# First attention of a four-stage kernel: pair weights spread over 128 rows by DMA from a DRAM scratch instead of by matmuls

## What was changed

The weights are no longer split in a high and a low part. They are turned into 16 rows, copied to SBUF, written to a DRAM scratch, and from there eight DMA reads fill 128 rows each, 64 copies of each row of a pair. VectorE multiplies V by these rows instead of by a PSUM bank.

```diff
-            wgt_rows = sb("wgt_rows", [2 * H, T], F32R)
+            wgt_rows = sb("wgt_rows", [H, T])
+            wgt_spread = sb("wgt_spread", [P, PAIRS, T])
...
+        rows_dram = nc.dram_tensor("rows_dram", (B, H, T), F32, kind="Internal").ap()
...
                 if e == 2:
+                    for b in range(B):
+                        sp.wait_ge(s["wgt_rows_ok"], level("wgt_rows_ok", 0, b, 1))
+                        sp.dma_start(rows_dram[b], wgt_rows[:]).then_inc(rows_out, 16)
+                        sp.wait_ge(rows_out, 16 * (b + 1))
+                        for n in range(PAIRS):
+                            if b > 0:
+                                sp.wait_ge(s["vw_ok"], level("vw_ok", 0, b - 1, n + 1))
+                            sp.dma_start(wgt_spread[:, n], rows_dram[b, 2 * n:2 * n + 2, :].unsqueeze(1).broadcast_to([2, DK, T])
+                                         ).then_inc(spread_in[n], 16)
...
-                    copy(wgt_rows[:], bank[0:2 * H, :]).then_inc(s["wgt_rows_ok"], 1)
+                    if not isinstance(b, int) or b > 0:
+                        act.wait_ge(rows_out, b * 16)
+                    copy(wgt_rows[:], bank[0:H, :]).then_inc(s["wgt_rows_ok"], 1)
...
                 elif step == "spread":
-                    dve.wait_ge(s["spread"], level("spread", 0, b, n + 1))
+                    dve.wait_ge(spread_in[n], b * 16 + 16)
...
-                    v.tensor_tensor(vw[:, n], vt[:, n], bank[:], ALU.mult).then_inc(s["vw_ok"], 1)
+                    v.tensor_tensor(vw[:, n], vt[:, n], wgt_spread[:, n], ALU.mult).then_inc(s["vw_ok"], 1)
...
                 v.tensor_tensor(wgt[:], diag[:], inv[:], ALU.mult).then_inc(s["wgt_step"], 1)
-                dve.wait_ge(s["wgt_step"], level("wgt_step", 0, b, 2))
-                v.tensor_copy(wgt_parts[:, :, 0:H].bitcast(F32R), wgt[:]).then_inc(s["wgt_step"], 1)
-                dve.wait_ge(s["wgt_step"], level("wgt_step", 0, b, 3))
-                v.tensor_tensor(wgt_parts[:, :, H:2 * H].bitcast(F32R), wgt[:], wgt_parts[:, :, 0:H],
-                                ALU.subtract).then_inc(s["wgt_step"], 1)
...
-                        ins = nc.tensor.transpose(bank[0:2 * H, P * t:P * (t + 1)], wgt_parts[:, t], ident[:])
+                        ins = nc.tensor.transpose(bank[0:H, P * t:P * (t + 1)], wgt[:, t], ident[:])
...
-                elif step == "spread":
-
-                    pe.wait_ge(s["wgt_rows_ok"], level("wgt_rows_ok", 0, b, 1))
-                    mm(bank[:], pair_rows_r[:, n], wgt_rows[:], start=True, stop=True).then_inc(s["spread"], 1)
...
-                            if step in ("q", "k", "v", "turn_w", "spread", "turn_y", "turn_x"):
+                            if step in ("q", "k", "v", "turn_w", "turn_y", "turn_x"):
                                 take(proj_ps.index(step_bank(step, n)), (step, off, n))
```

More of the change, by code:

```diff
@@ L101, in build @@
         wgt = sb("wgt", [P, NT, H])
-        wgt_parts = sb("wgt_parts", [P, NT, 2 * H])
         mu = sb("mu", [P, 2])
@@ L152, in build @@
             po_raw = sb("po_raw", [P, PAIRS, P])
-            pair_rows = sb("pair_rows", [2 * H, PAIRS, P])
-            pair_rows_r = sb("pair_rows_r", [2 * H, PAIRS, P], F32R)
-            wgt_rows = sb("wgt_rows", [2 * H, T], F32R)
+            wgt_rows = sb("wgt_rows", [H, T])
+            wgt_spread = sb("wgt_spread", [P, PAIRS, T])
             w0_hi = sb("w0_hi", [P, 3, H * DK], F32R)
@@ L223, in build @@
             "w_turned": [(3, 0), (0, 0), (0, 0), (2 * NE + 1, 0)],
-            "w_hi": [(7, 0), (0, 0), (4, 0), (2 * NE + 2, 0)],
+            "w_hi": [(6, 0), (0, 0), (4, 0), (2 * NE + 2, 0)],
             "w_lo": [(3, 0), (0, 0), (6, 0), (2 * NE + 1, 0)],
@@ L243, in build @@
             "diag_ok": [(0, PAIRS), (0, 0), (0, 0), (0, 0)],
-            "wgt_step": [(0, 4), (0, 0), (0, 2 * GROUPS), (0, 0)],
+            "wgt_step": [(0, 2), (0, 0), (0, 2 * GROUPS), (0, 0)],
             "wgt_turned": [(0, 1), (0, 0), (0, GROUPS), (0, 0)],
             "wgt_rows_ok": [(0, 1), (0, 0), (0, GROUPS), (0, 0)],
-            "spread": [(0, PAIRS), (0, 0), (0, 0), (0, 0)],
             "vw_ok": [(0, PAIRS), (0, 0), (0, 0), (0, 0)],
@@ L287, in build @@
         e_in = [ctx.enter_context(nc.semaphore(f"e_in{i}")) for i in range(RAW_SLOTS)]
+        rows_out = ctx.enter_context(nc.semaphore("rows_out"))
+        spread_in = [ctx.enter_context(nc.semaphore(f"spread_in{i}")) for i in range(PAIRS)]
         def level(name, stage, b, k):
@@ L507, in build @@
         block = ctx.enter_context(nc.Block())
+        rows_dram = nc.dram_tensor("rows_dram", (B, H, T), F32, kind="Internal").ap()
         x_dram = a["L0_attn_x"].rearrange("b (t p) d -> b p t d", p=P)
         out_dram = out.rearrange("b (t p) d -> b p t d", p=P)
-        N_FIRST, N_X, N_W0, N_TURN, N_REST = 16 * 3, 16 * (B - 1), 16 * 3, 16 * 18, 16 * 9
+        N_FIRST, N_X, N_W0, N_TURN, N_REST = 16 * 3, 16 * (B - 1), 16 * 3, 16 * 17, 16 * 9
         N_QK = 16 * (9 + 6 * GROUPS)
@@ L529, in _ @@
                     sp.dma_start(sub_f[SUB * i:SUB * (i + 1), n], a[name].rearrange("(r p) k -> p r k", p=SUB)).then_inc(turn_in, 16)
-            sp.dma_start(pair_rows[:], a["pair_rows"]).then_inc(turn_in, 16)
             sp.dma_start(po_raw[:].rearrange("p c (h v) -> p (c h) v", h=2),
@@ L762, in _ @@
             act.wait_ge(turn_in, N_TURN)
-            copy(pair_rows_r[:], pair_rows[:]).then_inc(s["w_hi"], 1)
             for n, bank in enumerate(turn_banks):
@@ L1306, in attention_step @@
                 elif step == "turn_w":
-                    pe.wait_ge(s["wgt_step"], level("wgt_step", 0, b, 4))
+                    pe.wait_ge(s["wgt_step"], level("wgt_step", 0, b, 2))
                     for t in range(NT):
-                        ins = nc.tensor.transpose(bank[0:2 * H, P * t:P * (t + 1)], wgt_parts[:, t], ident[:])
+                        ins = nc.tensor.transpose(bank[0:H, P * t:P * (t + 1)], wgt[:, t], ident[:])
                     ins.then_inc(s["wgt_turned"], 1)
-                elif step == "spread":
-                    pe.wait_ge(s["wgt_rows_ok"], level("wgt_rows_ok", 0, b, 1))
-                    mm(bank[:], pair_rows_r[:, n], wgt_rows[:], start=True, stop=True).then_inc(s["spread"], 1)
                 elif step == "turn_y":
@@ L1332, in wait_read @@
                 name, k = {"q": ("q_ok", n + 1), "k": ("k_ok", n + 1), "v": ("v_ok", n + 1),
-                           "turn_w": ("wgt_rows_ok", 1), "spread": ("vw_ok", n + 1), "turn_y": ("y_copied", 1),
+                           "turn_w": ("wgt_rows_ok", 1), "turn_y": ("y_copied", 1),
                            "turn_x": ("xt_lo_ok", 1)}[step]
@@ L1342, in attention_turn @@
                 else:
-                    last = {0: ("turn_w", -2, 0), 1: ("spread", -2, PAIRS - 1)}
+                    last = {0: ("turn_w", -2, 0), 1: ("turn_y", -3, 0)}
                     if b == B:
@@ L1368, in attention_turn @@
                             elif u == 1 and isinstance(b, int) and b == 0:
+                                pe.wait_ge(s["w_hi"], 5)
+                            elif u == 2 and isinstance(b, int) and b == 0:
                                 pe.wait_ge(s["w_hi"], 6)
-                            elif u == 2 and isinstance(b, int) and b == 0:
-                                pe.wait_ge(s["w_hi"], 7)
                             elif u < 2 and (not isinstance(b, int) or b > 0):
```

## The program it belongs to

```python
def _L0_attn_ref(x, P_q, P_k, P_v, P_o):
    Q = jnp.einsum('bmd,hdk->bhmk', x, P_q)
    K = jnp.einsum('bmd,hdk->bhmk', x, P_k)
    V = jnp.einsum('bmd,hdv->bhmv', x, P_v)
    logits = jnp.einsum('bhmk,bhnk->bhmn', Q, K) * math.sqrt(D_K)
    logits = jnp.where(causal[None, None], logits, -jnp.inf)
    key_weights = jax.nn.softmax(logits, axis=-1)
    o = jnp.einsum('bhmm,bhmv->bhmv', key_weights, V)
    return jnp.einsum('bhmv,hdv->bmd', o, P_o)

x = x + _layernorm(_L0_attn_ref(_layernorm(x), ...))   # the stage of the change
x = x + _layernorm(_L0_ffn_ref(_layernorm(x), ...))
x = x + _layernorm(_L1_attn_ref(_layernorm(x), ...))
x = x + _layernorm(_L1_ffn_ref(_layernorm(x), ...))
```

## Where the time went without the edit

| what | value |
|---|---|
| median of 3 runs (lowest, highest) | 1655.65 us (1653.09, 1657.77) |
| the profiled execution: time, span | 1643.52 us, 1641.7 us |
| TensorE busy in the span | 1459.5 us (89%) |
| VectorE, ScalarE, GpSimd busy | 1038.8, 856.7, 562.6 us |
| 356 to 425 us, about one turn of the first stage: TensorE, VectorE, ScalarE, GpSimd busy | 63.88, 49.30, 44.63, 40.14 us of 69 |
| the same stretch: granted TensorE clock, share of full speed | 0.98 |
| first stage | from the start to about 596 us |
| last setup transfer issued on the DMA queue | 80.11 us |

### One profiled run, no edit

The page is one execution under the profiler, slowest core; times in us unless marked ns, Lnnn a source line. Parts: engine busy times, 40 slices in busy tenths (PEclk is TensorE's granted clock), DMA queues, the critical chain, the costliest instruction groups (busy, mean ns, idle before and its releaser), DMA issues.

```text
span 1641.7 us, 32507 instructions
## 1 busy us (share of the span) xinstructions
PE 1459.5 (89%) x11178; PEld 871.2 (53%) x11178; DVE 1038.8 (63%) x2269; ACT 856.7 (52%) x1995; POOL 562.6 (34%) x737
## 2 busy tenths in 40 slices
PE   5889999999999868688999999998986999999997
PEld 3444444444444336355555555555545777777775
DVE  4766867668676649646556565565525677667665
ACT  4666666566666522145445454444544545555553
POOL 2655656556565514000000000000001555555555
PEclk9999999999999969559768787787877999999999
DMA  7100000000000000000000000000001000000000
GB/s 143 25 1 1 1 0 0 0 0 0 0 0 1 1 20 1 1 2 4 2 3 3 3 3 3 3 3 3 3 2 50 1 8 6 2 5 6 6 7 13
DMA packets 40258, 13.77 MB, mean 8 GB/s; under 512 B 23440, under 2 KB 39836, under 8 KB 40148
## 3 DMA queue, kind: packets, MB, share of 16 engines
q1 hardware_dynamic: 40148, 12.27, 3.3%
HBM read 9.64 MB, written 2.10 MB: 7 GB/s over the span
## 4 chain that ended last, share of the span: by engine, by line
PE 50%; issue 17%; DVE 16%; POOL 9%; ACT 4%; SPq 1%; DMA 1%; POOLq 0%; ACTq 0%; DVEq 0%
POOL act_lo L687 7%; PE proj_ps L1482 6%; PE proj_ps L1285 6%; PE unit_ps L1379 5%; PE unit_ps L1525 4%; PE proj_ps L1327 4%; PE proj_ps L1287 3%; PE proj_ps L1286 3%; PE unit_ps L1521 3%; DVE negmax L1051 2%; ACT probs L749 2%; DVE negmax L1166 2%; DVE delta L966 2%; PE score_ps L1525 2%; DVE qa L1130 1%
## 5 line engine op out<-in xcount | busy, mean ns | idle before, releaser
L629 POOL TENSOR_TENSOR on_diag<-probs,ident 128x256 f32<-128x256 f32 x256 | 186.7, 729 | 208.0 <-ACT probs L749 205.7
L749 ACT ACTIVATE probs<-unit_ps,negmax 128x128 f32<-128x128 f32 (+3 forms) x352 | 183.7, 533 | 77.0 <-DVE negmax L1051 75.9
L1166 DVE TENSOR_REDUCE negmax<-unit_ps 128x2 f32<-128x768 f32 (+3 forms) x160 | 132.3, 847 | 135.2 <-PE unit_ps L1525 135.2
L687 POOL TENSOR_TENSOR act_lo<-act_s,act_hi 128x512 fp32r<-128x512 f32 x128 | 164.1, 1289 | 144.7 <-ACT act_hi L884 144.5
L851 ACT ACTIVATE pt<-unit_ps 128x256 f32<-128x256 f32 (+1 forms) x192 | 114.4, 632 | 132.4 <-PE unit_ps L1525 129.9
L1051 DVE TENSOR_REDUCE negmax<-unit_ps 128x2 f32<-128x256 f32 (+3 forms) x176 | 141.8, 818 | 55.7 <-PE unit_ps L1379 50.5
L1379 PE MATMUL unit_ps<-k_all,q_all 64*128 64x128 f32 (+3 forms) x704 | 147.5, 497 | 0.0
L1238 DVE TENSOR_TENSOR act_f<-silu,unit_ps 128x512 f32<-128x512 f32 x144 | 97.5, 685 | 76.3 <-ACT silu L900 72.1
L1521 PE MATMUL unit_ps<-sub_bf 32*128 32x96 bf16 (+3 forms) x2816 | 114.7, 218 | 34.7 <-DVE qa L1130 26.3
L612 POOL TENSOR_TENSOR prstd<-pvar,power 128x4 f32<-128x4 f32 x32 | 32.3, 1009 | 329.3 <-DVE pvar L934 328.6
L900 ACT ACTIVATE silu<-unit_ps 128x512 f32<-128x512 f32 x144 | 85.2, 597 | 110.9 <-PE unit_ps L1287 104.4
(11 more groups left out here) (231 smaller groups left out, 3325.1 us busy)
## 6 DMA issues: line engine op xcount, KB each, us to landing
x<-in_L_attn_x SPq DMA_DIRECT2D x8, 256.0 KB, 4.6
out<-x SPq DMA_DIRECT2D x8, 256.0 KB, 2.3
qa<-negmax_rows SPq DMA_DIRECT2D x64, 8.0 KB
w_raw<-in_L_attn_P_q SPq DMA_DIRECT2D x1, 512.0 KB, 5.4
w_raw<-in_L_attn_P_k SPq DMA_DIRECT2D x1, 512.0 KB, 7.3
w_raw<-in_L_attn_P_v SPq DMA_DIRECT2D x1, 512.0 KB, 7.6
po_raw<-in_L_attn_P_o SPq DMA_DIRECT2D x1, 512.0 KB, 4.4
e_raw<-in_L_ffn_Wg SPq DMA_DIRECT2D x4, 128.0 KB, 2.3
```

The source lines that it names most:

```text
L629: nc.gpsimd.tensor_tensor(on_diag[:, u % 2], probs[:, u % NU, :, P * t:P * (t + 1)], ident[:].unsqueeze(1).broadcast_to([P, 2, P]), ALU.mu ...
L687: nc.gpsimd.tensor_tensor(act_lo[:, n % NA, i], (act_s if n else act_f)[:, i], act_hi[:, n % NA, i].bitcast(F32), ALU.subtract).then_inc(s ...
L749: nc.scalar.activation(probs[:, u % NU, i, 0:w], score_units[u % NU][:, i, 0:w], ACT.Exp, bias=negmax[:, t, 2 * c + i:2 * c + i + 1], accu ...
L1166: v.tensor_reduce(negmax[:, t, GH * g + 2 * pair:GH * g + 2 * pair + 2], fill_ps(2 * (SLOTS * g + u))[:, :, at:at + P * (t + 1)], AX_X, AL ...
```

## Timing with the edit

Slower: a run takes 1.8% more time than it did.

The changed kernel takes 1682.33 us (median of 4 runs, 1675.19 to 1691.46); the kernel before, timed beside it, took 1655.45 us. The ratio is 1.018 (95% interval 1.0124 to 1.0236): slower by 1.2 to 2.4%, where 1630 us was forecast. The profiled execution has a span of 1674.5 us, against 1641.7 us before.

What follows compares the result with a forecast made beforehand. The prediction took TensorE to set the pace in the first attention; 22 us from removed matmuls and waits plus 4 us after the last batch made 26 us. It forecast 1630 us, 1612 to 1647 us in 8 of 10 cases.

Steps and rivals of the forecast that it cites:

- TensorE sets the pace: First attention: TensorE busy 63.88 of 69 us; removing matmuls and waits gives at most about 45 us, about half counted: 22.
- The first read lands 4.6 us after the write: Each batch: copy, write and first read take 7.5 us, to about 372.8; VectorE stalls about 1 us, partly absorbed.
- The later products come some 6 us apart: Within a batch: VectorE's later products come some 6 us apart, wider than a transfer's landing.
- After the last batch the projection starts as each product comes: Behind the last batch: products no longer alternate with matmuls, so the output projection starts with each product; about 4 us gained.
- The strongest way to the other side: In each batch late spread reads hold VectorE and TensorE: 48 us less 26, about 1678 us; chance of slower 0.07.

## Review

### Why the prediction was wrong

The main cause of the slower time: each read that spreads a pair's weights has an outermost dimension of 2 on its DRAM side, and no more than two of the 16 DMA engines work on it. While the reads run, the DMA share is 0.13, two packets are under way nearly all the time, and the rate is 50 GB/s, so 256 KB take 5.27 us. Most of the loss lies behind the last batch, where eight such reads follow one another with no other work between them: 51.4 us where it was 27.8. Issued as two transfers of 64 rows, with the same bytes from the same addresses, the reads ran at a share of 0.56 and 163 GB/s, and the kernel took 1626.52 us, 0.9869 of the kernel before, where the change as it stands took 1682.33 us, 1.018 of it. With 128 different addresses but the outermost dimension of 2 kept, it took 1686.25 us. (There V was multiplied by other numbers.) So it is the shape, not the address.

The Trainium skill has this rule, in the page "DMA: Bandwidth & Descriptors", section "Rules for kernel authors": the slowest dimension of the access patterns decides how many of the 16 engines take part, and an outermost dimension of fewer than 16 keeps the transfer on at most that many. The traces agree: a share of 0.13 of 16 engines is two.

Point by point:

- *TensorE sets the pace, and taking the eight matmuls and their waits out of a turn gives about half of their upper bound, 22 us over eight batches, 2.75 us a turn.* The direction held where no read was late, the size only in part. With the reads of the later batches left out, the five turns from the second to the sixth took 66.4 us on average, 2.9 us less than before, and all seven 459.6 us, 15.3 us less. With the split reads the five averaged 67.6 us, and all seven took 465.2 us, 9.7 us less. The difference between these two was not taken further.
- *The first read lands 4.6 us after the write and the first product stalls about 1 us, which TensorE's lead partly absorbs.* This step failed. The 4.6 us were the landing of another transfer of 256 KB, that of x, whose outermost dimension is 128; bytes alone did not price the new one. In the last batch the first product came 7.7 us after the first read was issued (569.58 to 577.30). The write was cheaper than assumed, 1.55 us in place of 2.3. In the turns VectorE stood 3.1 to 3.3 us, the lead did not absorb it, and a turn of 68.67 us stayed at 68.80 us though TensorE had 3.4 us less to do.
- *The later products come some 6 us apart, wider than a landing.* True from the second turn on, where a read every 5.27 us is just quick enough. It hid the weakness: with 1 us a product to spare, everything depends on units lying between the products.
- *After the last batch the projection starts as each product comes, about 4 us gained.* This step failed worst. The structure was as said, and TensorE did start at 578.14 instead of 582.36. But no units lie between the last batch's products, which before came as little as 1.57 us apart, and the sum had no term for eight reads one behind the other: they set the distance, 5.27 us each. From the last copy of the weight rows to the last copy of y it took 51.4 us where it had taken 27.8, so 23.7 us were lost. With only the last batch's reads split, this stretch was 18.7 us and the kernel took 1642.43 us, 0.993 of the kernel before. With all reads split it was 20.4 us, 7.4 us less than before: at that rate a gain was there, and larger than forecast.
- *The strongest way to the other side: late reads hold VectorE and TensorE in each batch, 1678 us.* Late reads are the cause, but that the number is so close to 1682.33 us is luck. The prediction calls its 6 us a batch "more than is saved" and then takes the saving off once more. Against the kernel with the reads of the later batches left out, late reads cost 20 us in the seven turns together, under 3 us each, and 34 us in the one stretch behind the last batch.

The kernel with all reads split came out at 1626.52 us, near the 1630 us forecast for the change, and that too is partly luck: the kernel before took 1646.9 us beside it, so the gain was 20 us and not 26, with the turns giving less than forecast and the stretch behind the last batch more.

The three later stages, which the change does not touch, differ by 7.6 us between the two profiled runs. The profiled run before was 12 us under its median, so this is not put down to the change. In the traces of the four altered kernels these stages took 1059 to 1065 us, however the reads were made; whether the change has any part in that is not shown.

### What to carry to other kernels

Price a DMA by its shape, not by its bytes alone: look at the outermost dimension of each side (here the DRAM side had 2 and the SBUF side 128), and take as a yardstick only a transfer of the same outer size. A broadcast that puts two sources outermost and the copies inside can be cut, so that the long dimension is outermost; here cutting it in two took 5.27 us per read to about 1.6 us (an estimate, 256 KB at 163 GB/s). And look separately at the stretch behind the last turn of a pipeline: a transfer that just keeps up with the turns is the whole path where there is no other work between its uses.

### What the runs showed of the hardware that was not expected

The issuing queue itself is held while slow transfers are under way: the eight issues of the last batch took it 30.64 us, and one took 5.15 us in the median over the stage. With two half-size reads in place of each, the sixteen issues of the last batch took 10.59 us, and one took 0.60 us in the median over the stage. The page gave no landing time for the slow reads; the distance of the products that wait for them stands for it here.

VectorE's product of 128x512 took 0.665 to 0.690 us with a PSUM operand. With both operands in SBUF it took 0.683 us in the median but up to 1.27 us, longer above all at the first product of a turn (0.79 to 0.98 us from the second turn on). With two half-size reads in place of each one took 1.16 us at 366.51 us, where no wait stood before it. What slows it there was not tried.
